# x2 transposed by DMA instead of TensorE in a graph-attention and mixture-of-experts kernel, with the order of the neighbouring work moved

**Profile.** One profiled execution on the slowest core, in us unless ns is written; L12 is line 12 of the kernel. 1 busy time (PEld: TensorE's weight loads), 2 busy tenths in 40 slices (PEclk: granted clock), 3 DMA queues, 4 the chain that ended last, 5 costly groups with the idle time before them and its releaser, 6 DMA issues. The chain is left out here.

```text
span 1237.1 us, 24210 instructions
## 1 busy us (share of the span) xinstructions
PE 1190.9 (96%) x7818; PEld 702.4 (57%) x7818; DVE 805.3 (65%) x2249; ACT 511.4 (41%) x902; POOL 491.8 (40%) x531
## 2 busy tenths in 40 slices
PE   7899999999999999999999999899999999999995
PEld 4345455455455454454454454577677777777773
DVE  6667677677677687687687686777664444444442
ACT  3345335435335345345345344233333333333331
POOL 1010431432432422423423422378555545755454
PEclk9999999999999999999999999999999999999998
DMA  8113533533533533524524321499988888988886
GB/s 272 52 52 102 198 114 103 194 118 103 191 110 110 189 102 121 189 90 132 186 80 146 144 79 55 149 264 235 197 175 177 174 177 179 239 175 175 175 174 85
DMA packets 119797, 184.92 MB, mean 149 GB/s; under 512 B 42400, under 2 KB 46496, under 8 KB 119712
## 3 DMA queue, kind: packets, MB, share of 16 engines
q0 software_dynamic: 31680, 75.65, 28.3%
q1 hardware_dynamic: 88032, 108.14, 27.6%
HBM read 82.95 MB, written 92.41 MB: 142 GB/s over the span
## 5 line engine op out<-in xcount | busy, mean ns | idle before, releaser
L579 POOL DMA_INDIRECT sorted_x<-X2S,slot x128 | 125.0, 976 | 237.3 <-DVE X2S L899 201.5
L1443 PE MATMUL ACC<-VV,PR 128*128 128x512 f16 x768 | 177.9, 382 | 17.2 <-DVE VV L1304 16.3
L1443 PE MATMUL ACC<-XN,W1H 128*128 128x256 f16 (+1 forms) x1440 | 189.4, 249 | 0.0
L1443 PE MATMUL ACC<-XN,W1L 128*128 128x256 f16 (+1 forms) x720 | 163.7, 249 | 0.0
L1443 PE MATMUL ACC<-XTH,WM 128*128 128x512 f16 x512 | 156.1, 381 | 0.0
L1443 PE MATMUL ACC<-TT,XTH 128*128 128x512 f16 x512 | 152.3, 379 | 0.0
L1443 PE MATMUL ACC<-WV,XTH 128*128 128x512 f16 x496 | 147.5, 379 | 0.0
L622 POOL DMA_INDIRECT out_dram<-XTH,token x72 | 112.8, 1567 | 84.1 <-ACT XTH L791 69.9
L622 POOL DMA_INDIRECT out_dram<-XTL,token x68 | 106.3, 1563 | 87.0 <-ACT XTL L791 66.2
L1443 PEld LDWEIGHTS ACC<-XN,W1H 128*128 x1440 | 128.2, 98 | 9.2
L1443 PEld LDWEIGHTS ACC<-VV,PR 128*128 128x128 f16 x768 | 71.1, 98 | 102.8 <-DVE VV L1304 23.2
(11 more groups left out here) (242 smaller groups left out, 2152.6 us busy)
## 6 DMA issues: line engine op xcount, KB each, us to landing
XBUF<-sorted_x SPq DMA_DIRECT2D x50, 528.0 KB, 5.0
XBUF<-in_x_dram SPq DMA_DIRECT2D x16, 1024.0 KB, 5.4
ADJ<-in_adj_dram SPq DMA_DIRECT2D x16, 1024.0 KB, 5.3
out_dram<-XBUF SPq DMA_DIRECT2D x16, 1024.0 KB, 5.0
XBUF<-sorted_x SPq DMA_DIRECT2D x40, 264.0 KB, 5.0
wraw<-in_L_ffn_W_dram SPq DMA_DIRECT2D x16, 512.0 KB, 6.2
sorted_x<-X2S,slot POOLq DMA_INDIRECT x128, 3.8
out_dram<-XTH,token POOLq DMA_INDIRECT x72, 5.9
```

Source lines behind the costliest of these rows:

```text
L579: pool.indirect_dma_start(out=sorted_x[c], out_offset=bass.IndirectOffsetOnAxis(ap=slot[:, par, j, c:c + 1], axis=0), in_=X2S[:, par, j, : ...
L1443: last = pe.matmul(bank, left(a, k), right(c, k), start=(k == 0 and n == 0), stop=(k == whole - 1 and n == 2))
```

**Starting point.**

| | before |
|---|---|
| median of 3 runs | 1239.55 us (1239.29 to 1241.34) |
| profiled execution's own time | 1238.82 us |
| its span in the trace | 1237.1 us |
| granted TensorE clock, mean | 0.993 of full speed |
| TensorE busy | 1190.9 us, 96% |
| VectorE busy | 805.3 us, 65% |
| ScalarE busy | 511.4 us, 41% |
| GpSimd busy | 491.8 us, 40% |

**Computes.**

```python
# x (16, 512, 512) f32, adj (16, 512, 512) int32; 8 experts, top 2, capacity dimension 256
def gnn(feature, graph, weight, wq, wk):
    output = einsum('bni,io->bno', feature, weight)
    q = einsum('bni,io->bno', feature, wq)
    k = einsum('bni,io->bno', feature, wk)
    alpha = einsum('bno,bmo->bnm', q, k)
    alpha = maximum(alpha, 0.0) * (graph != 0)
    alpha = softmax(alpha, axis=1)
    return einsum('bnm,bmo->bno', alpha, output)

def ffn(x, Wg, W1, W2):
    xf = x.reshape(T, D)
    logits = xf @ Wg
    topk_scores, topk_idx = top_k(logits, 2)
    probs = softmax(topk_scores)
    combine[t, topk_idx] += probs
    h = relu(einsum('td,edc->etc', xf, W1))
    y = einsum('etc,ecd->etd', h, W2)
    return einsum('te,etd->td', combine, y)

x = x + gnn(layernorm(x), adj, weight, wq, wk)
x = x + ffn(layernorm(x), Wg, W1, W2)
```

**Change tried.** For batches 0 to 14, ScalarE writes the high fp16 half of x2 from the rows and the layernorm factors (in the space of XN), VectorE subtracts it from GpSimd's rows to get the low half, and eight DMA transposes issued by SyncE write X2T (128x512 fp16 each). TensorE no longer transposes those batches; the last batch keeps the old way. X2T holds all four row tiles, and the four tiles' logits stand together behind the first attention product. ScalarE evicts the fourth V product ahead of the normalised rows XN of the next batch, whose writing now also waits for the eight transposes. On VectorE the order of route and of the low halves of the transposed rows moves behind the first attention eviction, and place behind the third. GpSimd scatters a batch's rows one batch later. The loads of the next x wait behind the transposes of the high half. In the last batch ScalarE writes the zero pads, and the early tables on VectorE stand behind the V evictions. The diff, without the declarations and the calls after the last batch:

```diff
...
         X2S = sb("X2S", [P, 2, JT, WIDE], F32)
-        X2T = sb("X2T", [P, 2, 2 * KT, P], F16)
+        X2T = sb("X2T", [P, JT, 2, KT, P], F16)
...
         HH = RL[:, :, :].rearrange("p a n -> p (a n)").bitcast(F16).rearrange("p (b a n) -> p b a n", b=2, a=2)
+        X2R = XN[:, :, :].rearrange("p j d -> p (j d)").bitcast(F16).rearrange("p (a j d) -> p a j d", a=2, j=JT)
         YF = [t[:, a, :, :].rearrange("p j n -> p (j n)").bitcast(F32).rearrange("p (s d) -> p s d", s=SUB)
...
+            def x2_t(r, a, tiles=range(JT)):
+                for j in tiles:
+                    sp.wait_ge((x2t_high, x2t_low)[a], 4 * r + j + 1)
+                    if a == 0 and j == 0 and not (isinstance(r, int) and r == 0):
+                        sp.wait_ge(logits_psum, 4 * r)
+                    settle(sp)
+                    sp.dma_start_transpose(X2T[:, j, a], X2R[:, a, j]).then_inc(x2t_loaded, 16)
             def load_x(b, par, first=False):
                 if not first:
                     sp.wait_ge(x2_ready, 4 * (b - 1))
+                    settle(sp)
+                    sp.wait_ge(x2t_high, 4 * (b - 1))
                     settle(sp)
...
                 b = 2 * i + par
+                routed = not isinstance(b, int) or b > 0
+                if routed:
+                    x2_t(b - 1, 0, (0, 1))
                 if not last:
                     load_adj(b + 2)
+                if routed:
+                    x2_t(b - 1, 0, (2,))
+                if routed and not (last and par == 1):
+                    load_x(b + 1, 1 - par)
+                if routed:
+                    x2_t(b - 1, 0, (3,))
+                    x2_t(b - 1, 1)
                 if not (last and par == 1):
-                    if not (isinstance(b, int) and b == 0):
-                        load_x(b + 1, 1 - par)
                     load_weights(i + par, 1 - par, b + 1)
...
                     pool.wait_ge(rows_scattered[par], 2 * JT * 16 * turn)
-                    pool.wait_ge(x2t_psum, 4 * (r - 1))
+                    pool.wait_ge(x2t_low, 4 * (r - 1))
                 settle(pool)
...
                     rows(r, 1 - par, i - 1 + par)
+                if not static or b > 1:
+                    scatter(r - 1, par)
                 if not (last and par == 1):
...
                     scatter(r, 1 - par, (2, 3))
-                elif not static or b > 0:
-                    scatter(r, 1 - par)
...
                 for j in tiles:
-                    if j == 0 and not isinstance(b, int):
+                    if j == 0 and (not isinstance(b, int) or b > 0):
                         act.wait_ge(xnt_psum, 4 * b)
-                    elif j == 0 and b > 0:
-                        act.wait_ge(xnt_psum, 4 * b)
+                        if not isinstance(b, int) or b > 1:
+                            act.wait_ge(x2t_loaded, 2 * JT * 16 * (b - 1))
                     act.activation(XN[:, j, :], Xt(par, j), ACT.Identity, scale=rr[:, 0, j:j + 1],
...
-            def x2_t(r, j):
-                act.wait_ge(x2t_psum, 4 * r + j + 1)
-                if not isinstance(r, int) or r > 0 or j >= 2:
-                    act.wait_ge(logits_psum, 4 * r + j - 1)
-                act.activation(X2T[:, j % 2, 0:KT, :], TX[j % 2][:, :].rearrange("p (k n) -> p k n", k=KT),
+            def x2_high(r, par, tiles):
+                act.wait_ge(ln2_scale, 2 * (r + 1))
+                for j in tiles:
+                    act.activation(X2R[:, 0, j, :], Xt(par, j), ACT.Identity, scale=rr[:, 1, j:j + 1],
+                                   bias=nb[:, 1, j:j + 1]).then_inc(x2t_high, 1)
+            def x2_t_last(j):
+                act.wait_ge(x2t_psum, j + 1)
+                if j == 0:
+                    act.wait_ge(logits_psum, 4 * (B - 1))
+                act.activation(X2T[:, j, 0], TX[j % 2][:, :].rearrange("p (k n) -> p k n", k=KT),
                                ACT.Copy).then_inc(x2t_high, 1)
             def gate(r):
                 act.wait_ge(logit_gap, r + 1)
                 act.activation(gx[:, :], DL[:, :], ACT.Exp, scale=k_gate[:, 0:1]).then_inc(gate_exp, 1)
+            def clear_pad(i):
+                ready, count = ((mask_ready, B), (relu_ready, 4 * B), (maskt_loaded, 16 * JT * B),
+                                (prob_low_ready, 4 * B))[i]
+                act.wait_ge(ready, count)
+                act.activation(pads[i], ones16[:, 0:1].unsqueeze(2).broadcast_to([P, pads[i].shape[1], WIDE]), ACT.Copy,
+                               scale=0.0).then_inc(pads_cleared, 1)
...
+                routed = not isinstance(b, int) or b > 0
                 for j in range(JT):
                     t_high(j)
+                    if j == 2 and routed:
+                        x2_high(b - 1, 1 - par, (0, 1))
...
-                routed = not isinstance(b, int) or b > 0
+                if routed:
+                    x2_high(b - 1, 1 - par, (2, 3))
                 relu(0)
                 relu(1)
                 for j in range(JT):
-                    if j == JT - 1 and routed:
-                        x2_t(b - 1, 0)
-                        x2_t(b - 1, 1)
                     exp_and_high(j)
                     if j + 2 < JT:
                         relu(j + 2)
                 for j in range(JT):
-                    if j == 2 and routed:
-                        x2_t(b - 1, 2)
-                        x2_t(b - 1, 3)
-                    if j == 3 and front:
-                        xn_tiles(b + 1, 1 - par, (0, 1))
+                    if j >= 2 and not front:
+                        clear_pad(j - 2)
                     if not routed and j < 2:
                         continue
                     act.wait_ge(v_psum, 4 * b + j + 1)
                     act.activation(VV[:, 0, j, :], ACC[j][:, :], ACT.Copy, scale=TO32).then_inc(v_high, 1)
+                if not front:
+                    clear_pad(2)
+                    clear_pad(3)
                 if front:
-                    xn_tiles(b + 1, 1 - par, (2, 3))
+                    xn_tiles(b + 1, 1 - par)
                     xt_high(b + 1, 1 - par, [0, 1])
...
-            def x2_low(r, j):
+            def x2_low(r, par, j):
                 dve.wait_ge(x2t_high, 4 * r + j + 1)
-                dve.tensor_tensor(X2T[:, j % 2, KT:2 * KT, :], TX[j % 2][:, :].rearrange("p (k n) -> p k n", k=KT),
-                                  X2T[:, j % 2, 0:KT, :], ALU.subtract).then_inc(x2t_low, 1)
+                dve.wait_ge(x2_ready, 4 * r + j + 1)
+                settle(dve)
+                dve.tensor_tensor(X2R[:, 1, j, :], X2S[:, par, j, 0:D], X2R[:, 0, j, :],
+                                  ALU.subtract).then_inc(x2t_low, 1)
+            def x2_low_last(j):
+                dve.wait_ge(x2t_high, 4 * (B - 1) + j + 1)
+                dve.tensor_tensor(X2T[:, j, 1], TX[j % 2][:, :].rearrange("p (k n) -> p k n", k=KT),
+                                  X2T[:, j, 0], ALU.subtract).then_inc(x2t_low, 1)
...
             v_first_low(1)
-            dve.wait_ge(x_loaded[1], 16)
-            statistics(1, 1, 0)
...
                 step(dve.tensor_tensor(trow[:, 0:count], entry_iota[:, 0:count], tst[:, 0:count], ALU.subtract))
-            def clear_pads():
-                dve.wait_ge(prob_low_ready, 4 * B)
-                for rows in pads:
-                    dve.memset(rows, 0.0).then_inc(pads_cleared, 1)
...
                         mask(b + 1)
+                    if j == 2 and routed:
+                        x2_low(b - 1, 1 - par, 0)
+                        x2_low(b - 1, 1 - par, 1)
...
                                          op0=ALU.mult, op1=ALU.subtract).then_inc(chunk_low, 1)
+                if not routed:
+                    dve.wait_ge(x_loaded[1], 16)
+                    statistics(1, 1, 0)
+                if routed:
+                    x2_low(b - 1, 1 - par, 2)
+                    x2_low(b - 1, 1 - par, 3)
...
                 for j in range(JT):
-                    if j == JT - 1 and routed:
-                        x2_low(b - 1, 0)
-                        x2_low(b - 1, 1)
                     inverse_sum(j)
...
                     statistics(b + 1, 1 - par, 0)
-                if routed:
-                    x2_low(b - 1, 2)
-                    x2_low(b - 1, 3)
                 for j in range(JT):
-                    if j == 0 and not front:
-                        clear_pads()
-                    if j == 2 and not front:
-                        early_table()
                     if j == 3 and front:
...
                                              op0=ALU.mult, op1=ALU.subtract).then_inc(v_low, 1)
-                if routed:
-                    route(b - 1)
-                if front:
-                    xt_low(b + 1, 1 - par, [0, 1])
+                if not front:
+                    early_table()
                 if not front:
                     early_factors()
                 for j in range(JT):
+                    if j == 1 and routed:
```

(70 more changed lines are left out.)

**Predicted.** TensorE was taken to set the time where the change acts: 26.7 (transposes) + 4 (V wait) + 1.5 (last batch) - 1.5 (routing) = 30.7 us off 1239.55, about 1209 us, range 1199 to 1224 us.

**Effect.** The edit cost 2.8% of the run time.

The changed kernel takes 1274.45 us (median of 4 runs, 1272.13 to 1278.54) against 1239.42 us (4 runs): a ratio of 1.0285, 95% interval 1.0252 to 1.0317. It is slower by 35 us. The forecast was 1209 us, range 1199 to 1224. One execution was slow beside the others of its kernel and is left out of the times: it is the 1364.89 us of the kernel further down that holds five transposes back (its other three took 1342.69 to 1355.43 us), and its rows are the only profile of that kernel.

What follows compares the result with a forecast made beforehand.

Steps and rivals of the forecast that it cites:

- the eight new DMA transposes: On SyncE's queue, 10 to 21 us into the batch: some 10.3 us, expected to hide since logits come after 33 us.
- Two groups of x2 transposes off TensorE: TensorE, each batch: two groups of eight x2 transposes go, 1.78 us a batch, 26.7 us over 15 batches.
- The wait of 0.76 us for the fourth low half of V: TensorE's only idle time in a batch: about 0.5 us stays, a gain of 0.25 us a batch, 4 us in all.
- VectorE's routing steps: Between first attention eviction and freeing of TX banks, about 2.5 us: allowed cost 0.1 us a batch, 1.5 us in all.
- The strongest way to the other side: Transposes behind the x load land late; XN and logits hold TensorE 2.8 us a batch, about 1251 us; slower 0.04.
- the 1 to 2 us allowed: Last batch, with its pads off VectorE: may give 1 to 2 us, entered in the sum as 1.5 us.

**Why the prediction was wrong.**

The direction was wrong: a gain of 30.7 us was forecast, and the kernel lost 35 us. The step that failed is the one that put the eight new DMA transposes at 10.3 us of queue time and let them hide, without a look at the other transfers of the same stretch.

**The main cause.** The change also moves GpSimd's scatter. It used to start at the end of a batch, and now it starts 10 us into the next one, some 12 us later, and runs beside the eight new transposes, the 1 MB load of adj, the 1 MB load of x and the 0.5 MB load of weights. It moves 2.16 MB. In one batch the x load landed after 16.7 us; its median was 5.4 us before. VectorE waited 4.87 us for it and did the low halves of V only after the statistics of x, so TensorE stood 4.32 and then 1.12 us where it had stood 0.76 us, and its next nine matmuls took 3.51 instead of 2.10 us. With nothing but the scatter put a further 23 us later in the batch, behind the next layernorm factors, the kernel took 1211.5 us: 63 us less than the changed kernel and 27 us less than the one before. The two profiled executions are 57.3 us apart (spans of 1271.0 and 1213.7 us), and TensorE's rows name 55.4 us of it: the waits for the low halves of V are 37.1 us shorter (53.7 and 16.6 us), the attention products 14.7 us (194.6 and 179.9 us) and the transposes of XN 3.6 us (36.2 and 32.6 us).

**What of it is whose.** Neither part does it alone. The late scatter in the kernel before gave 1239.8 against 1238.7 us, and the transposes with the scatter out of their way gave 1211.5 us. The slack of x tells why. With the late scatter alone, x was issued 11.9 us into the batch, landed after 12.2 us and was there 3.9 us ahead of need. In the changed kernel it is issued 15.2 us in (3.3 later, since three transposes now stand ahead of it too), takes 16.7 us (4.5 longer), and VectorE wants it at 27.0 instead of 28.0 us (1.0 earlier): 8.8 less 3.9 makes 4.9 us late, and the wait is 4.87 us. With the scatter moved away x is issued 14.7 us in and takes 6.6 us, 5.6 us ahead of need.

**Sum of traffic, or a particular pair.** Issuing only the adj load later, with the scatter and all eight transposes in place, brought 1220.8 us and x in 6.8 us, so the pair of scatter and transposes is not enough. Holding the last five transposes back until x was there left x at 14.8 us and cost more (1350.2 us), since the weights' load stands behind them. What fits all the runs is that the stretch holds too much traffic, with x and the weights, wanted first, issued behind transfers that are not; but moving the adj load took it both out of the stretch and from its place ahead of x in the queue, and no run separates the two. The DMA engines are full: in the changed kernel their busy share is 1.10 and 1.12 in the two stretches of 6 us behind the x load, while TensorE still runs. (The first group of numbers is the stretch, then come the busy times of TensorE, its weight load, VectorE, ScalarE and GpSimd, and the last three are clock, DMA share and GB/s. A share above 1 is how the profile adds up packet times; read it as full.)

```profile
486.00:492.00 6.00, 6.00 (x29) 2.74 (x28) 4.09 (x13) 4.68 (x10) 1.92 (x2) 1.00 1.10 118
492.00:498.00 6.00, 6.00 (x29) 2.74 (x28) 1.32 (x4) 2.56 (x6) 0.00 (x0) 1.00 1.12 372
498.00:504.00 6.00, 1.68 (x6) 0.43 (x4) 4.62 (x11) 0.60 (x1) 1.43 (x3) 0.85 0.83 190
504.00:510.00 6.00, 4.88 (x52) 2.85 (x51) 3.81 (x12) 3.38 (x5) 0.35 (x2) 0.86 0.44 93
```

In the kernel before with the late scatter alone the engines are full beside the x load too (1.01, and 1.12 in the next 6 us), and nothing waits:

```profile
518.00:524.00 6.00, 6.00 (x33) 3.04 (x31) 3.89 (x14) 4.32 (x9) 4.74 (x5) 1.00 1.01 392
```

So full engines are no loss by themselves; the loss begins when x lands after its need. What the transposes add shows in the bytes: at a full share these engines move 392 GB/s here, and 118 GB/s in the changed kernel's stretch from 486 us, in which the transposes run.

The Trainium skill, page "DMA: Bandwidth & Descriptors", section "Queues, rings and completion order", says that each DMA engine takes turns between the queues with work for it, a packet at a time. The runs agree as far as they go: with the late scatter in the kernel before, both the x load (5.4 to 12.1 us) and the scatter's own DMAs (3.8 to 6.7 us) take longer to land, so neither goes wholly ahead of the other.

**The clock.** The last two rows show a mean granted clock of 0.85 and 0.86 of 2.4 GHz; that is a mixture of its two levels, 2.4 and 1.2 GHz. TensorE stood for 4.32 us and then gave nine matmuls in 3.51 us; with the scatter moved away it did not stand there, and the same nine took 2.10 us. The Trainium skill, page "TensorE: Matmul & The Clock Gate", section "Part 1: The HAM clock gate (the "warmup" mystery)", says that the throttled level is the default and that activity releases it, and the trace agrees: once TensorE runs again the clock is back, 1.00 in the stretch from 510 to 516 us. The price is 1.4 us in this batch. Together, against the kernel with the scatter moved away: waits 5.44 less 1.09, and 1.41 for the clock, make 5.8 us a batch, against 5.6 us between the two kernels' batches (51.31 and 45.69 us).

**Step by step.**

- Two groups of x2 transposes off TensorE, 1.78 us a batch: they are gone, but even with the scatter out of the way the batch falls only by 1.2 us, from 46.9 to 45.7. Of the missing 0.6 us, 0.33 is the wait of the next step, which grew; the rest was not traced.
- The wait of 0.76 us for the fourth low half of V, of which about 0.5 us was to stay: that VectorE and not ScalarE sets it was right, the size was off. Without the collision it is 1.09 us, longer than before. TensorE comes to it not 2.2 but 2.6 us earlier in the batch (33.2 against 35.8 us), because both groups of logits, 0.41 us each, leave the stretch ahead of it, and I had counted one. VectorE, whose steps set it, starts the half at 33.5 instead of 35.8 us, 2.3 us earlier and not 2.5, and evicting V earlier on ScalarE changes nothing there: ScalarE starts that eviction at 516.95 and VectorE takes the half only at 519.20, behind the maximum over the weights.
- The eight transposes as 10.3 us of queue time that would hide: this is the step that failed. I priced them at 1.28 us each, took the loads behind them as landing in their old times, and did not count the scatter, though the change moves it into the same stretch. The price itself held where the scatter was away: the eight took 11.0 us there (2.58, 1.20 and 7.18). With the scatter beside them they took 21.3 us, the last five alone 16.97 us, and the x load 16.7 instead of 5.4 us.
- VectorE's routing steps, moved ahead of the freeing of the banks TX0 and TX1, were allowed 0.1 us a batch: in the changed kernel and in the one with the scatter moved away TensorE's rows name no wait for those banks, and what the move costs was not measured.
- The strongest way to the other side, for a time of 1251 us, put the lateness in the transposes and logits behind the x load. The lateness was in the x load itself, and it reached TensorE through the statistics and the low halves of V, not through XN or the logits.
- The start was left out of the sum: the exponent step for the first weights now stands behind the second T product instead of the first, and a 4.94 us wait there is gone, with the slow matmuls behind it (seven in 2.90 us, 0.41 us each, against 0.22 us). The first scores begin at 44.7 instead of 51.0 us, a gain of 6.3 us. With the scatter moved away, the last score begins 24.3 us earlier than before, 18.0 us of it by the 15 batches at 1.2 us, and the first expert product 26.8 us earlier, which leaves 2.5 us to the last batch, near the 1 to 2 us allowed (waits of 4.5 us for V are gone there, and one of 3.8 us for a routing step is new). So that kernel is 27 us below the one before, near the 30.7 us forecast, but partly by luck: a start that was not in the sum makes up for batches that gain 1.2 us where 1.9 us were forecast.

**Open.** With the transposes of the low halves left out the kernel took 1254.5 us: x landed no sooner (15.1 against 13.8 us), yet it gained 20 us over the changed one. Its profile names 5.6 us of shorter waits for V and 2.6 us of shorter attention products; the rest is not accounted for.

**What to carry to other kernels.**

Price a transfer by what else is in flight in the same stretch, and list every transfer whose place a change moves, those of other engines too: here a scatter that cost nothing in either place alone cost 63 us beside new DMA transposes and the loads. For each load ask when it is issued, how long it then takes, and when its reader wants it; a load that is wanted first should be issued ahead of transfers that have a batch of time. And where an engine does its steps in a fixed order, a late load also holds every later step that doesn't need it.

**What the runs showed of the hardware.**

- A DMA transpose of 128x512 fp16 within SBUF holds SyncE's queue 1.2 to 1.3 us in most batches without a scatter beside it (two in 2.58 us, one in 1.20 us). Five of them beside the x load held it 6.7 to 8.1 us, and 12.0 to 17.5 us with the scatter there as well; whatever SyncE is to issue next waits as long.
- The 120 transposes raise the hardware queue's share from 27.6% of 1237.1 us to 36.2% of 1213.7 us in the kernel with the scatter moved away: by that estimate 98 us of all 16 engines, 0.8 us each, for 128 KB.
- The 1 MB load of x lands in 5.4 us when the adj load ahead of it has landed, in 12.1 us beside the scatter and the adj load, and in up to 16.8 us beside the transposes as well; beside the transposes and the scatter, but without the adj load, in 6.8 us.
